# Scores first in the self-attention steps, key copies ahead of the second item's query copies, low key parts through ScalarE's queue

### What is the reference?

```python
# layer 0 (x: 32 x 56 x 128, ctx: 32 x 1500 x 128)
q, k, v = split(layernorm(x) @ sa_wqkv)
result = x + merge(softmax(q k^T * 128**-0.5 + causal + padding) v) @ sa_wproj + sa_bproj
k2, v2 = split(layernorm(ctx) @ ed_wkv)
result += merge(softmax((layernorm(result) @ ed_wq) k2^T * 128**-0.5) v2) @ ed_wproj + ed_bproj
result += relu(layernorm(x) @ ff_w1 + ff_b1) @ ff_w2 + ff_b2
# layer 1
q, k, v = result @ Wq + bq, ctx @ Wk + bk, ctx @ Wv + bv
out = layernorm(result + merge(softmax(q k^T * 8**-0.5) v) @ Wo + bo)
```

### Which lines change?

There are three parts. In self-attention each TensorE step begins with the score of pair p+2 (it stood between the transpose of the normalised rows and the query projection), each ScalarE step begins with the exponential of pair p+1 (it stood behind the reads of the probabilities), and each VectorE step does denominators and shift ahead of the normalisation and the statistics. At the start of a cross-attention stage the query copies of item 1 are issued behind the key copies of item 0. In every item the four copies of the low key part are issued by ScalarE, behind its third exponential, and SyncE's eight copies of the high part no longer wait for the low part.

```diff
     def vector_step(dve, p, u, has):
...
+        if has(1):
+            denominators(dve, p + 1, 1 - u)
+        if has(2):
+            shift(dve, p + 2, u)
         if has(-2):
             normalise(dve, p - 2, u)
-        if has(1):
-            denominators(dve, p + 1, 1 - u)
         if has(-1):
             residual_and_statistics(dve, p - 1, 1 - u)
-        if has(2):
-            shift(dve, p + 2, u)
 
     def scalar_step(act, p, u, has):
+        if has(1):
+            exponential(act, p + 1, 1 - u)
         if has(-1):
             read_weighed(act, p - 1, 1 - u)
         if has(3):
             stage_queries(act, p + 3, 1 - u)
         if has(0):
             read_probabilities(act, p, u)
-        if has(1):
-            exponential(act, p + 1, 1 - u)
...
     def tensor_step(pe, p, u, has):
+        if has(2):
+            score(pe, p + 2, u)
         if has(0):
             turn_probabilities(pe, p, u)
         if has(-1):
             project_out(pe, p - 1, 1 - u)
         if has(-2):
             transpose_xhat(pe, p - 2, u)
-        if has(2):
-            score(pe, p + 2, u)
...
     def copy_keys(sp, q, u, first):
         sp.wait_ge(m["k_hi_done"], 3 * (q + 1))
-        sp.wait_ge(m["k_lo_done"], 3 * (q + 1))
         if not first:
             sp.wait_ge(m["slot_read"], slot(q - 2, TILE_SLOT[NT - 1]) + 1)
-        for part, src in enumerate((k_hi, k_lo, k_hi)):
+        for part, src in ((0, k_hi), (2, k_hi)):
             for g in range(G):
                 sp.dma_start(k_op[u][32 * part:32 * part + 32, g, :].bitcast(F32),
                              src[32 * g:32 * g + 32, :].bitcast(F32)).then_inc(m["copied"], 16)
+
+    def copy_low_keys(act, q, u, first):
+        act.wait_ge(m["k_lo_done"], 3 * (q + 1))
+        if not first:
+            act.wait_ge(m["slot_read"], slot(q - 2, TILE_SLOT[NT - 1]) + 1)
+        for g in range(G):
+            act.dma_start(k_op[u][32:64, g, :].bitcast(F32), k_lo[32 * g:32 * g + 32, :].bitcast(F32)
+                          ).then_inc(m["copied"], 16)
...
-        for n in range(1, 5):
+        for n in range(1, 3):
+            exponential(act, b, u, n, kind, first)
+        if prepare:
+            copy_low_keys(act, b + 1, 1 - u, first)
+        for n in range(3, 5):
             exponential(act, b, u, n, kind, first)
...
             copy_queries(sp, 0, 0, True)
-            copy_queries(sp, 1, 1, True)
...
             copy_keys(sp, 0, 0, True)
+            copy_queries(sp, 1, 1, True)
...
             for a in range(3):
                 high_keys(act, 0, a, True)
+            copy_low_keys(act, 0, 0, True)
```

### What does the profiler show before the change?

How to read it: one execution, slowest core, us unless ns; L and a number is a source line. 1 busy time by engine, 2 the same in 40 slices (tenths; PEclk the granted TensorE clock), 3 DMA queues, 4 the chain that set the end, 5 groups by cost and what they waited for, 6 DMA issues and landing times. The chain is left out here.

```text
span 1852.4 us, 57224 instructions
## 1 busy us (share of the span) xinstructions
PE 1687.1 (91%) x20868; PEld 1354.9 (73%) x20868; DVE 1320.8 (71%) x3011; ACT 1149.7 (62%) x1501; POOL 628.7 (34%) x577
## 2 busy tenths in 40 slices
PE   4688759999999999999997579999999999999994
PEld 4544438888888888888886458888888888888874
DVE  3566458888888888888873357777777777777755
ACT  2255546666666666666665546666666666666662
POOL 1377534454555555555530211111111111111103
PEclk9899879999999999999998789999999999999998
DMA  3000045665555565656650256666666666666630
GB/s 91 1 0 0 1 85 134 137 142 138 140 140 139 141 140 139 140 139 141 139 111 18 57 124 141 140 140 139 139 139 139 139 138 139 140 139 142 133 65 21
DMA packets 92241, 206.97 MB, mean 112 GB/s; under 512 B 53532, under 2 KB 59452, under 8 KB 92156
## 3 DMA queue, kind: packets, MB, share of 16 engines
q1 hardware_dynamic: 90188, 204.85, 49.7%
q10 hardware_dynamic: 1968, 0.96, 0.3%
HBM read 51.83 MB, written 0.92 MB: 28 GB/s over the span
## 5 line engine op out<-in xcount | busy, mean ns | idle before, releaser
L987 DVE TENSOR_REDUCE c_part_max<-ps 128x1 f32<-128x500 f32 x1344 | 828.7, 671 | 240.2 <-PE ps L1100 231.0
L1020 ACT ACTIVATE c_probs<-ps 125x896 f32<-125x896 f32 x768 | 700.8, 917 | 219.6 <-PE ps L1124 137.8
L1124 PEld LDWEIGHTS ps<-c_q_op,c_k_op 103*125 103x125 f32 x3072 | 431.4, 190 | 164.2 <-issue 79.1
L1124 PE MATMUL ps<-c_q_op,c_k_op 103*125 103x224 f32 x3072 | 483.6, 287 | 37.1 <-issue 28.1
L1100 PE MATMUL ps<-c_k_hi,c_q_blk 128*128 128x500 f32 x1344 | 503.1, 444 | 3.6 <-DVE c_k_lo L978 1.4
L936 POOL TENSOR_TENSOR c_q_op<-c_q_parts,quad_mask 96x224 fp32r<-96x224 f32 x256 | 135.3, 558 | 869.0 <-DMA c_q_parts<-oT_all 625.4
L1140 PE MATMUL ps<-c_probs,c_v_op 125*32 125x168 f32 (+1 forms) x12288 | 323.9, 262 | 0.0
L1140 PEld LDWEIGHTS ps<-c_probs,c_v_op 125*32 125x32 f32 x12288 | 284.3, 110 | 43.1 <-ACT c_probs L1020 14.8
L1100 PEld LDWEIGHTS ps<-c_k_hi,c_q_blk 128*128 128x128 f32 x1344 | 226.2, 190 | 77.2 <-DVE c_part_max L987 53.1
L1081 PE MATMUL ps<-c_ctxT,wk 128*128 128x500 f32 x384 | 198.8, 603 | 0.5 <-ACT c_ctxT L1027 0.5
L1112 PE MATMUL ps<-wv,c_ctxT 128*125 128x128 f32 x1536 | 194.0, 276 | 0.0
(11 more groups left out here) (141 smaller groups left out, 1367.4 us busy)
## 6 DMA issues: line engine op xcount, KB each, us to landing
c_k_op<-c_k_hi SPq DMA_DIRECT2D x512, 187.5 KB, 5.4
c_raw<-in_ctx_dram SPq DMA_DIRECT2D x64, 750.0 KB
c_k_op<-c_k_lo SPq DMA_DIRECT2D x256, 187.5 KB, 5.3
c_q_parts<-q_hi SPq DMA_DIRECT2D x512, 7.0 KB, 4.0
c_q_parts<-oT_all SPq DMA_DIRECT2D x256, 7.0 KB, 2.7
x_all<-in_x_dram SPq DMA_DIRECT2D x1, 896.0 KB, 4.8
out_dram<-p_yb SPq DMA_DIRECT2D x8, 112.0 KB, 1.8
w<-in_L_xattn_ff_w_dram ACTq DMA_DIRECT2D x1, 256.0 KB, 7.1
```

The source lines that it names most:

```text
L987: nc.vector.tensor_reduce(part_max[:, i // 3, i % 3:i % 3 + 1], ps[:, 4 + i % 3, 0:JB], AX.X, ALU.max).then_inc(m["max_done"], 1)
L1020: nc.scalar.activation(probs[(NT * u + n) % NB][:, :].rearrange("p (a n) -> p a n", a=2), ps[0:JP, 2 * k:2 * k + 2, 0:2 * GT], ACT.Exp).th ...
L1124: mm = nc.tensor.matmul(ps[0:JP, 2 * k + g // 2, GT * (g % 2):GT * (g % 2) + GT], k_op[u][:, g, JP * n:JP * n + JP], q_op[u][:, g, :, :].r ...
```

### How fast was the old version?

| | |
|---|---|
| time, median of 3 runs | 1855.37 us (1854.26 to 1858.52) |
| profiled execution, its own time | 1854.12 us |
| its span in the trace | 1852.4 us |
| TensorE matmul busy | 1687.1 us (91%) |
| VectorE busy | 1320.8 us (71%) |
| ScalarE busy | 1149.7 us (62%) |
| GpSimd busy | 628.7 us (34%) |
| DMA queue of SyncE | 204.85 MB, 49.7% of 16 engines |

### What was predicted before the run?

The prediction took TensorE to bound the two cross-attention stages except at their starts. It summed 1855.4 - 8 - 6 (starts) - 3 (drain) + 5 (ScalarE's issues) = 1843 us, range 1834 to 1886.

### What happened to the run time?

New time over old: 1.054, so slower.

The changed kernel took 1957.27 us (median of 4 runs, 1956.48 to 1958.79), against 1856.0 us for the kernel before in the same comparison: a ratio of 1.054, with a 95% interval of 1.0524 to 1.0556. The change made the kernel slower by about 101 us.

A forecast was written before the change was run, and what follows sets the result against it.

The forecast's parts named there:

- the price of the issues on ScalarE: Cross-attention items: four low key copies take 2.93 us to issue, as on SyncE; 5 us charged for both layers.
- 2.6 us of room: ScalarE's 1.67 us idle between third and fourth exponentials, plus half of the third's 1.82 us; the issues nearly fit.
- The condition that it named as the favourable one: Cross-attention items: ScalarE's queue issues the low copies while the third exponential still runs, giving 2.6 us to issue them.
- The slower way that the prediction named: Issues begin only after the third exponential, delaying the value projection 0.8 us in 62 items: about 1888 us; slower overall 0.36.
- The starts of the layers: Cross-attention starts: the first score's wait for item 0's key copies shrinks about 8 us in layer 0, 6 in layer 1.
- the looped steps: Self-attention: waits for ScalarE shrink, but the query projection follows its transpose with no score between; steps stay nearly as long.
- the drain: End of self-attention: the last exponential comes earlier, easing a 1.46 us wait with slow transposes behind it; about 3 us gained.

### Why the prediction failed

The forecast was 1843 us, faster by 12 us; the kernel took 1957 us, slower by 101 us.

**The main cause** is that ScalarE now issues four DMA copies in each item, between its third and its fourth exponential, while SyncE issues eight others. These four issues take about 4.0 us of ScalarE's queue and hold the fourth exponential, and with it TensorE's value projection, in every item: TensorE stands idle for 87.7 us ahead of that projection, where it stood 0.0 us before, and an item takes 24.4 us instead of 22.84 us. The move of these four copies to ScalarE's queue, with all else as before, took 1953.75 us by itself. With SyncE's copies held back until ScalarE had issued its own, it took 1886.17 us, and with two of the four copies given back to SyncE, 1862.14 us, where the kernel before took 1855 to 1858 us beside them.

**The step that failed** is the price of the issues on ScalarE. The prediction took 2.93 us for the four, as SyncE's queue had needed alone, set that against 2.6 us of room, and charged 5 us for both layers together. The condition that it named as the favourable one did hold: the issues begin while the third exponential still runs (600.91 us, the exponential ends at 601.66 us). The size was wrong, for two reasons.

- The price was read from a queue that issued alone. Where both issue in the same few microseconds, a copy took a median of 0.96 us on ScalarE's queue and 0.85 us on SyncE's, against 0.60 us on SyncE's queue before. With SyncE held back, ScalarE's four took 2.45 us: the added time comes with the other queue's copies, not from ScalarE's own issuing.
- What sticks out of the room was discounted. By the prediction's own numbers 0.3 us in 62 items would have been 20 us, not 5. Nothing later in the item takes such a delay up, because TensorE has almost no other idle time: the 1.7 us by which the exponential starts late came back as 1.6 us per item.

The slower way that the prediction named, 0.8 us in each item and 1888 us, had the right place, but a false condition (issues only after the exponential) and half the size.

What makes the issues longer is open. The Trainium skill (Perfetto Trace Analysis, section "DMA Instruction — HWDGE (DVE, Sync)") says that two sequencers share one block that makes the descriptors (DVE and Sync there; which two issue it calls a choice of the compiler), that each locks it for itself, and that the wait for this lock counts in the profiled time of the DMA instruction. A wait for this lock does not account for all that the traces show. In the changed kernel ScalarE's first issue took 0.52 us beside SyncE's second and third, which took 0.59 and 0.60 us as they do alone (medians in layer 0); the later ones were the long ones. With two of the four copies given back, SyncE's fifth and sixth took 1.81 and 1.57 us in one item after ScalarE's issues were over. In the kernel before, where SyncE alone issued, its fourth copy took 1.14 us in layer 1 (median). So copies issued shortly before, from either queue, can go with a long issue; no run here takes a lock and a backlog of copies apart.

The Trainium skill (DMA: Bandwidth & Descriptors, section "Issuing engines are not separate DMA queues") says that issuing from several engines saves only the time that a sequencer needs to initiate a DMA. The traces agree that little is saved: the twelve copies of an item took 7.3 us from two queues and 8.4 us from one (medians over the items), where the four low ones had taken 2.9 us.

**The starts of the layers.** Expected were 8 and 6 us from putting the second item's queries behind the first keys and issuing the low parts from a second queue; the changed kernel gained 6.7 and 5.0 us. The sizes came out near, in part by chance. The queue's order alone shortens the starts by 11.6 and 4.4 us and takes the kernel to 1845.9 us, and the low copies on ScalarE's queue alone shorten them by 2.7 and 1.3 us. Together they do not add: in the full change ScalarE's four issues, 4.83 us at the start of layer 0, delay the work behind them there, and cost a part of the gain again.

**Self-attention.** The prediction said that the looped steps would stay nearly as long and that the drain would gain 3 us. The drain did: its last four steps took 18.4 us instead of 21.6 us. The looped steps did not: eleven of them went from 8.16 to 9.02 us each, 9.4 us together. The first of them began another 4.1 us later, of which 1.5 us also appear in the runs that left self-attention as it was. The stage ended 10.3 us later, and alone this part took 1867.44 us. The prediction had seen that the query projection would follow its transpose with no score between, and gave it no price. In the trace it waits 0.54 to 0.61 us in each step, where the score had covered this time. With the projection moved behind the weighing of the values, which covers the wait again, the kernel took 1861.61 us: its ratio to the kernel beside it fell from 1.0059 to 1.0021, so more than half of the loss came back. The rest goes with waits for the normalised rows, which VectorE now makes behind its shift; that was not tested by a run. In the changed kernel a lower clock adds to it: before, all looped steps ran at a granted clock of 1.00, after the change four of eleven had 0.69 to 0.82 and took 9.2 to 11.0 us, the other seven 7.7 to 8.95 us. What brought the lower clock is open. In one such step TensorE had waited 0.85 us for the normalised rows and 0.54 us for the projection's input before its scores slowed down, but the step before it, at the full clock, came behind waits of 0.96 and 0.61 us for the same two.

### What carries over to other kernels?

Issuing a DMA is work for the queue that does it, though no busy share shows it: before moving issues to a compute engine, read their length from a timeline in which the other queue issues at the same time, and set it against the idle gap of the very place. If TensorE is the bound and has no slack behind that place, as here, nearly all that sticks out is paid, once per item, so multiply it by the items before calling it small. In a pipeline on one in-order engine, the piece of work between a transpose and the matmul that uses its result can be what covers the read between the two; moving it elsewhere, as here, lays that read bare.

### What was not expected of the hardware?

Two queues issued these copies little faster than one: the twelve of an item took 7.3 us from SyncE and ScalarE together, against 8.4 us from SyncE alone (medians). An issue could also be long with no other queue issuing beside it: 1.81 and 1.57 us for SyncE's fifth and sixth copies in an item where ScalarE had issued two and was done, against 0.59 us for most copies of the kernel before. And ScalarE's queue did begin to issue while an exponential was still running, 0.75 us before its end, but the fourth exponential did not begin until the last of the four issues was over.
